# A two-layer attention kernel: x loaded one step further ahead, and slots of the first layer's statistics, normalisations, division and query projection moved

**Profile.** How to read it: one execution, slowest core, us unless ns; L and a number is a source line. 1 busy time by engine, 2 the same in 40 slices (tenths; PEclk the granted TensorE clock), 3 DMA queues, 4 the chain that set the end, 5 groups by cost and what they waited for, 6 DMA issues and landing times. The chain is left out here.

```text
span 770.6 us, 26873 instructions
## 1 busy us (share of the span) xinstructions
PE 678.2 (88%) x10778; PEld 506.0 (66%) x10778; DVE 476.0 (62%) x1254; ACT 364.2 (47%) x726; POOL 182.5 (24%) x274
## 2 busy tenths in 40 slices
PE   3598888888888888888887999999999999999996
PEld 2366677676677677655564676667766676677774
DVE  5455676567666766756764665567556666566652
ACT  5356666666576656643342333333343233333342
POOL 5213333333333333322210121202121121201200
PEclk9698999899899889989997999999999999999999
DMA  5976877777777766615650653556444663547610
GB/s 126 254 199 154 202 186 178 160 191 191 191 191 191 191 164 172 176 54 124 165 154 13 179 160 111 130 136 177 136 123 107 165 177 116 135 103 179 161 34 29
DMA packets 176029, 115.24 MB, mean 150 GB/s; under 512 B 10434, under 2 KB 167778, under 8 KB 175970
## 3 DMA queue, kind: packets, MB, share of 16 engines
q1 hardware_dynamic: 175970, 114.40, 58.7%
HBM read 59.86 MB, written 54.53 MB: 148 GB/s over the span
## 5 line engine op out<-in xcount | busy, mean ns | idle before, releaser
L707 DVE TENSOR_REDUCE mx<-ps_s 128x8 f32<-128x512 f32 x256 | 165.0, 686 | 59.8 <-PE ps_s L984 59.2
L593 ACT ACTIVATE prob<-ps_s 128x512 f32<-128x512 f32 x256 | 146.0, 596 | 91.5 <-PE ps_s L1008 91.4
L1004 PE MATMUL ps_s<-mxT,pick 96*128 96x128 bf16 x1024 | 146.4, 229 | 4.3 <-DVE sg_o L858 2.4
L1008 PEld LDWEIGHTS ps_s<-qst,kbd 96*128 96x128 bf16 x2048 | 139.8, 117 | 12.6 <-issue 11.5
L1008 PE MATMUL ps_s<-qst,kbd 96*128 96x64 bf16 x2048 | 146.8, 202 | 0.0
L984 PE MATMUL ps_s<-kbd,qst 96*64 96x128 bf16 x2048 | 141.0, 293 | 5.4 <-DMA qst<-q_parts_dram 4.9
L984 PEld LDWEIGHTS ps_s<-kbd,qst 96*64 96x64 bf16 x2048 | 103.5, 123 | 26.7 <-issue 11.5
L1004 PEld LDWEIGHTS ps_s<-mxT,pick 96*128 96x128 bf16 x1024 | 108.8, 106 | 18.6 <-issue 8.9
L1022 PEld LDWEIGHTS ps_av<-prob,vbd 128*18 128x18 f32 x4096 | 59.9, 97 | 48.6 <-issue 44.1
L1022 PE MATMUL ps_av<-prob,vbd 128*18 128x64 f32 x4096 | 82.0, 221 | 0.0
L399 POOL TENSOR_TENSOR qpart<-q_rest,qpart 128x512 bf16<-128x512 f32 x32 | 37.2, 1164 | 187.5 <-ACT qpart L522 187.5
(11 more groups left out here) (127 smaller groups left out, 1008.5 us busy)
## 6 DMA issues: line engine op xcount, KB each, us to landing
kbd<-k_parts_dram SPq DMA_DIRECT2D x64, 384.0 KB, 6.8
qst<-q_parts_dram SPq DMA_DIRECT2D x32, 768.0 KB, 6.8
q_parts_dram<-qpart SPq DMA_DIRECT2D x32, 512.0 KB, 2.9
k_parts_dram<-kpart SPq DMA_DIRECT2D x32, 384.0 KB, 2.9
k_parts_dram<-kpart SPq DMA_DIRECT2D x32, 256.0 KB, 3.0
q_parts_dram<-qpart SPq DMA_DIRECT2D x32, 256.0 KB, 3.4
x<-in_x_dram SPq DMA_DIRECT2D x16, 256.0 KB, 7.5
ctx_sb<-in_ctx_dram SPq DMA_DIRECT2D x16, 256.0 KB, 6.4
```

Of the source, the lines that this page charges most:

```text
L593: nc.scalar.activation(prob[n % 4][:].rearrange("p h t -> p (h t)"), s2[n % 2][:], ACT.Exp).then_inc(exp_ok, 1)
L707: nc.vector.tensor_reduce(mx[:, 2 * g:2 * g + 2, :].rearrange("q b (g p) -> q g b p", p=NP)[:, :, :, p], s1[unit % 2][:].rearrange("q (g b ...
L1004: nc.tensor.matmul(s2[n % 2][:, 2 * S * g:2 * S * g + 2 * S], pick[:, NP * g + p, :], mxT[c.k][:, half, :], start=True, stop=False)
L1008: last = nc.tensor.matmul(s2[n % 2][:, S * j:S * j + S], kbd[c.k][:, h, :, p], qst[c.k][:, h, p, :], start=False, stop=j % 2 == 1)
```

**Timings so far.**

| What | Before |
|---|---|
| Median of 3 runs | 772.26 us (771.97 to 774.4) |
| The profiled execution: its time / its span | 772.35 us / 770.6 us |
| PE busy | 678.2 us (88%) |
| DVE / ACT / POOL busy | 476.0 (62%) / 364.2 (47%) / 182.5 us (24%) |
| Busy on PE, 130 to 230 us (first layer) | 87.54 of 100 us, granted clock 0.90 |
| Busy on PE, 420 to 520 us (second layer) | 96.75 of 100 us, granted clock 1.00 |
| DMA share and rate, 130 to 230 us | 0.75, 183 GB/s |

**Computes.**

```python
def _L0_xattn_ref(q, k, v, Wq, Wk, Wv):
    qp, kp, vp = relu(q @ Wq.T), relu(k @ Wk.T), relu(v @ Wv.T)
    qh, kh, vh = (t.reshape(B, N, 16, 8) for t in (qp, kp, vp))
    A = softmax(8 ** -0.5 * einsum('bqhd,bkhd->bhqk', qh, kh), axis=-1)
    return einsum('bhqk,bkhd->bqhd', A, vh).reshape(B, N, -1)

def _L0_ffn_ref(hidden_states, ...):
    # mean over tokens -> two small layers -> top 2 of 8 experts, gates
    # q, k, v = _svd_moe(...); attention with 16 heads; out = _svd_moe(ctx, ...)
    ...

x = x + _L0_xattn_ref(_layernorm(x), ctx_1024, ctx_1024, Wq, Wk, Wv)
x = x + _L0_ffn_ref(_layernorm(x), ...)
```

**Change tried.**

- SyncE: the load of x is split from that of the context, and x is asked for four chunks ahead of the step (`far`), the context three ahead as before. In the prologue the small vectors are asked for before the first stores, the first chunk's stacked operands are fetched before the load of chunk 2, and x of chunk 3 is loaded too.
- VectorE, first layer: the statistics of `ahead` go from slot 6 to slot 1, the first `divide` from slot 6 to slot 5.
- ScalarE, first layer: `result_apply` goes from slot 3 to slot 5, `ahead_apply` (the normalisation of x three chunks ahead) from slot 8 to slot 6; in the prologue the first three weights are copied before the first normalisation.
- TensorE, first layer: the query projection goes from slot 2 to slot 1, right behind the key projection; in the prologue the 12 remaining weights are turned in one go ahead of the first scores, not two at a time between them.

```diff
@@ walk @@
-                    step(ch(it, k + 2), ch(it, k + 1), ch(it, k), ch(it, k - 1), ch(it, k + 3))
+                    step(ch(it, k + 2), ch(it, k + 1), ch(it, k), ch(it, k - 1), ch(it, k + 3), ch(it, k + 4))
@@ SyncE @@
-                    put(ch(0, 0))
-                    load(ch(0, 2))
+                    vectors()
                     for j in range(2):
-                        if j == 1:
-                            vectors()
-                            put(ch(0, 1))
+                        put(ch(0, j))
                         sp.wait_ge(c_kbd, j + 1)
                         get(ch(0, j))
+                        if j == 0:
+                            load(ch(0, 2))
+                    load_x(ch(0, 3))
...
-                        load(ahead)
+                        load_ctx(ahead)
+                    if far is not None and far.layer == 0:
+                        load_x(far)
@@ ScalarE @@
+                    weights(range(3))
                     ahead_apply(ch(0, 0))
-                    weights(range(3))
...
-                        if n == 3 and done is not None and done.layer == 0:
+                        if n == 5 and done is not None and done.layer == 0:
                             result_apply(done)
...
+                        if n == 6 and ahead is not None and ahead.layer == 0:
+                            ahead_apply(ahead)
...
-                        if n == 8 and ahead is not None and ahead.layer == 0:
-                            ahead_apply(ahead)
@@ VectorE @@
-                        if n == 6 and ahead is not None and ahead.layer == 0:
+                        if n == 1 and ahead is not None and ahead.layer == 0:
                             ahead_stats(ahead)
...
-                        if n == (6, 5)[layer]:
-                            divide(att_c, 0)
-                        if n == 9:
-                            divide(att_c, 1)
+                        if n == 5 or n == 9:
+                            divide(att_c, n // 4 - 1)
@@ TensorE @@
+                    turn_weights(range(3, NW))
                     for u in range(8):
-                        if u < 6:
-                            turn_weights(range(3 + 2 * u, 5 + 2 * u))
                         scores(ch(0, 0), u)
...
                                     turn_x(prep)
                                     cross_keys(prep)
+                                    cross_queries(prep)
                                 else:
                                     project(prep, "q", pa[1], q_ps)
-                            if n == 2:
-                                if prep.layer == 0:
-                                    cross_queries(prep)
-                                else:
-                                    project(prep, "k", pa[0], k_ps)
+                            if n == 2 and prep.layer == 1:
+                                project(prep, "k", pa[0], k_ps)
```

More of the change, by code:

```diff
@@ L214, in single @@
             def single(i):
-                step(chunk(i + 2), chunk(i + 1), chunk(i), chunk(i - 1) if i else None, chunk(i + 3))
+                step(chunk(i + 2), chunk(i + 1), chunk(i), chunk(i - 1) if i else None, chunk(i + 3), chunk(i + 4))
             if first is not None:
@@ L263, in held, with load_x @@
                 return [v if isinstance(v, int) else sp.snap(sp.to_reg(v)) for v in values]
-            def load(c):
-                came, turned = held(c.u * 16, c.n - 1)
+            def load_x(c):
+                came, = held(c.u * 16)
                 if after(came):
@@ L269, in load, with load_ctx @@
                 sp.dma_start(x1[:, bass.ds(c.c * NP, NP), :], x_d[:, bass.ds(c.c * NP, NP), :]).then_inc(d_x[c.k], 16)
+            def load_ctx(c):
+                turned, = held(c.n - 1)
                 if after(turned):
@@ L272, in load @@
                 sp.dma_start(ctx_sb[c.k][:], c_d[:, bass.ds(c.c * NP, NP), :]).then_inc(d_ctx[c.k], 16)
+            def load(c):
+                load_x(c)
+                load_ctx(c)
             def put_q(c):
@@ L336, in first, with step @@
                         weight(n, d_w)
-                    put(ch(0, 0))
-                    load(ch(0, 2))
+                    vectors()
                     for j in range(2):
-                        if j == 1:
-                            vectors()
-                            put(ch(0, 1))
+                        put(ch(0, j))
                         sp.wait_ge(c_kbd, j + 1)
                         get(ch(0, j))
-                def step(prep, mxc, att_c, done, ahead):
+                        if j == 0:
+                            load(ch(0, 2))
+                    load_x(ch(0, 3))
+                def step(prep, mxc, att_c, done, ahead, far):
                     if ahead is not None and ahead.layer == 0:
-                        load(ahead)
+                        load_ctx(ahead)
+                    if far is not None and far.layer == 0:
+                        load_x(far)
                     if prep is not None:
```

**Outcome.** The edit saved 4.3% of the run time.

The changed kernel takes 741.21 us (median of 4 runs, 735.41 to 742.08) against 772.55 us; the ratio is 0.9566, 95% interval 0.952 to 0.9611. The profiled execution took 742.08 us, its span is 740.4 us; before, the span was 770.6.

The account below looks back on a forecast made before the run. The prediction took TensorE to bound the kernel, with idle time at the first layer's seams. Its terms, 32 - 8 + 7 + 4 = 35 us saved, gave 737 us, 8 times in 10 between 722 and 755.

Parts of the forecast that it names:

- the gain at the seam: Between first-layer steps: 2.3 us a step in 14 plain steps gives 32 us, less 8 for exponentials that come later.
- TensorE's two waits of a step: First-layer seam: second transpose waits 1.8 us for the first division, transposes of x 0.5 for the value copy; both removed.
- The wait of 0.5 us a step: First-layer seam: transposes of x wait for ScalarE's value copy, 2.3 us in five steps; the change removes it.
- the deduction for late exponentials: First layer, slots 5 and 6: exponentials behind a 1.65 us normalisation cost about 0.6 us a step, 8 in all.
- Fewer falls of the clock: After the first-layer seam: clock falls to 0.60; fewer falls may return some 0.5 us a step, 7 in all.
- enablers: First layer: the projection of q behind k and the early load of x cost TensorE nothing.
- the way to a slower time: Seam: stacked operands or exponentials come late, TensorE waits some 2.7 us a step, near 775 us; slower by over 0.3%: 0.03.
- The prologue, expected to give 4 us: First scores wait 4.93 us for fetched queries; fetch asked for 2 us sooner, turning weights fills the rest: 4 us gained.

**Why the prediction was right, and where it was not.**

The time forecast was 737 us, between 722 and 755; measured were 741.2. The direction, the place (the seam between steps of the first layer) and the size were right. The account of the cause was only partly so, and that the size came out so near is partly luck: the gain at the seam was some 11 us larger than foreseen, and 12 us of losses put at nothing made up for it.

**The main cause.** The gain comes from one move: the first layer's statistics of x go from slot 6 to slot 1, which needs x to be loaded a step earlier. Done alone on the kernel before, these two brought it to 744.1 us, where the whole change reached 741.2. The ratio to the kernel before, run beside each, is 0.957 in both cases (its median was 780.3 us beside the first, 772.6 beside the second). The first 14 steps take 280.1 us before, 244.7 with these two moves and 247.0 with everything, so these two carry all that the steps gain. Put back into the changed kernel, with the normalisation back in slot 8, the statistics took it to 792.4 us, where the normalisation back in slot 8 by itself left it at 743.9; that slow kernel loads x early too, so the early load only makes the move possible. The statistics head a chain: VectorE's statistics (1.25 us, behind the last maxima), POOL's scale and shift (1.8 us), ScalarE's normalisation (1.65 us), and behind it in ScalarE's order the value copy (1.26 us), for which TensorE's transposes of x wait. It ran from the copy of the maxima to those transposes in 6.0 us; without the wait for POOL it takes 3.25. The same 1.25 us of statistics also stood ahead of the first division.

**Two waits taken for two costs.** Here the prediction went wrong. It read TensorE's two waits of a step, 1.8 us for the division and 0.5 us for the value copy, as separate costs that add up, and put the second down to ScalarE's order, the 1.65 us of normalisation ahead of the copy. They were two pieces of the idle time that one chain imposes. With the division alone in slot 5 its wait went to zero, the other grew to 3.3 us, and the kernel took 797.0 us, 23 slower than the kernel before beside it (773.8). With the division put back into slot 6 in the changed kernel it took 738.7. The row that should have warned was in view: the normalisation had itself waited 2.67 us for POOL's shift, so ScalarE's order was not what made it late.

**The wait of 0.5 us a step** was 2.3 us over five steps, but it came in three of them only, 1.3 us where the clock was full and 0.7, 0.4 or nothing where the clock fell and slow work filled the time. A step of before at the full clock thus held 1.8 + 1.3 + 0.2 us of waits (the last for the maxima on their way to be turned), and lost 2.7 us (19.7 to 17.0), where the prediction had 2.3 less 0.6. This term was too small, and the deduction for late exponentials too large: they cost about 0.2 us a step (1.0 us in 100). The query projection behind the key projection, put at nothing, makes TensorE wait 0.3 us a step for the copied x.

**Fewer falls of the clock, expected to give 7 us.** They gave about 5.8. Windows of single steps, the first three of before and the last two of after: stretch, its us, PE, PEld, DVE, ACT and POOL busy, clock, DMA share, GB/s.

```profile
180.50:200.19 19.69, 16.41 (x324) 13.05 (x324) 13.53 (x44) 13.51 (x29) 7.00 (x12) 1.00 0.75 187
222.10:241.80 19.70, 17.68 (x324) 14.48 (x324) 13.54 (x44) 13.52 (x30) 7.01 (x12) 0.91 0.77 189
200.19:222.10 21.91, 19.42 (x324) 15.11 (x324) 13.51 (x44) 13.71 (x29) 6.99 (x12) 0.84 0.66 164
```

```profile
164.53:181.53 17.00, 16.36 (x325) 13.07 (x324) 13.33 (x44) 13.45 (x30) 6.96 (x12) 1.00 0.86 214
199.12:218.14 19.02, 17.23 (x324) 13.83 (x323) 13.43 (x44) 13.44 (x30) 6.94 (x12) 0.91 0.81 198
```

Before, steps at a mean clock of 0.91 were as long (19.7 us) as steps at 1.00, since the slow stretch lay where TensorE would have waited anyway. Four steps at 0.84 were not: they took 20.8 to 21.9 us, and they are the whole of the 7.4 us by which the thirteen steps behind the first (263.5 us) exceed thirteen of 19.7. After, the thirteen took 230.0 us, 9.0 more than thirteen of 17.0. Only two of them have a fall of the clock, each behind a wait for the fetched q operand (2.2 and 1.1 us); they take 19.9 and 19.0 us, some 0.8 more each than that wait explains. That is 1.6 us in place of 7.4, an estimate from these lengths; the other 7.4 of the 9.0 are the waits of the next paragraph.

**The fetched q operand, put at no cost.** The prediction called the early load and the query projection behind k enablers that cost nothing, and its sum had no term for fetches that come late. TensorE now waits 7.4 us in all, six times, for the fetched q operand, which it did not between 40 and 340 us before. It had named this as the way to a slower time, and the wait came at about a fifth of that strength (2.7 us in each of 14 steps would be 38). Whether the place of the x load in the queue makes it, or the shorter step alone, wasn't tried; the kernel with the normalisation back in slot 8 has the same load, a step of 17.8 us, and 0.9 us of such waits, and the slow kernel with the statistics back in slot 6 has the same load, steps of 20.8 us and more, and none, which speaks for the shorter step.

**The prologue, expected to give 4 us.** It brought 1.9 in these two traces (42.66 to 40.72 us). Traces scatter here: three kernels with the old order of the prologue took 42.7, 44.5 and 43.7 us to this point, five with the new one 40.0 to 40.7, and the means are 3.3 apart. The fetch of the q parts, for which the first scores wait, was issued at 23.10 us instead of 23.62, half a microsecond sooner and not two (that of the k parts at 21.20 instead of 22.24). And x of chunk 2, whose load now stands behind these fetches, arrives at 32.4 us, so that its statistics hold VectorE when the first maxima are due and TensorE loses 1.45 us there.

**Not foreseen:** 4.8 us given back behind the first layer's steps. Of these 3.2 are the last step, in whose serial chain the clock stood at 0.50 in the profiled execution, and 1.5 one step at the change of layers, which took 25.5 us and not 24.0, at a mean clock of 0.93. With the normalisation back in slot 8 the last step ran at the full clock (24.5 us). Neither is shown to be an effect of the change: with the statistics alone moved the step at the change of layers took 24.0 us and the last one 27.6.

As a sum: 2.7 us in thirteen steps are 35.1, plus 5.8 for fewer falls of the clock, less 7.4 for the fetched q operand, less 0.4 in the first step, plus 1.9 from the prologue, less 4.8 behind: 30.2, the difference of the spans.

**What stays open.** The division in slot 5, ScalarE's normalisation of x in slot 6 and q behind k each change the time by less than the runs can tell apart: 738.7, 743.9 and 736.1 us with one of them undone, against 741.2. The second normalisation (`result_apply`, slot 3 to 5) was never moved by itself. The division in slot 5 by itself is harmful as long as the statistics stand at the seam. Why the last step and the one at the change of layers are longer in some kernels than in others wasn't followed up.

**What to carry to other kernels.**

When the engine that bounds a kernel shows two waits close to each other, follow each releaser one step further back before adding them up: if the second one's engine was itself waiting (here ScalarE for POOL, 2.67 us a step), the waits can be one chain. Here they were, and moving its head brought nearly all of the gain, while moving the division alone cost 23 us. Work with slack of a whole step, such as statistics of data that can be loaded early, belongs in the middle of the step, under the bounding engine's longest run of work. The Trainium skill (TensorE: Matmul & The Clock Gate, "Architectural detail: the array is 16× 32×32, not 1× 128×128") says that ScalarE and VectorE take their instructions strictly in order; the trace agrees for ScalarE: the projections that the value copy reads had ended at 181.39 us, and it started at 185.11 us only as the normalisation of 183.55 us, itself late, was done.

**What the runs showed of the hardware.**

Two short idle stretches of TensorE, 1.8 and 1.3 us, with work between them, cost less than one of 3.3 us: the usual step went from 19.7 to 21.5 us with the same work and a mean clock of 0.91 to 0.92 in the steps compared. The idle time by itself doesn't explain it, as the one step with a single wait of 3.0 us and a clock of 1.00 took 19.7 us too. What differs is where the half clock falls: on work that ends in a wait anyway, or on work that everything waits for. A mean granted clock therefore says little about time until the place of the slow stretch is known: before the change, steps at 0.91 took no longer than steps at 1.00 (19.7 us), and steps at 0.84 took about 2 us more.
